# Residual rows read back earlier, final stores on another queue, and unequal last stages in a routed mixture-of-experts layer

### Which function is being tuned?

```python
x1 = x + attention(conditioned(x, W, A, Bm, scalings, adapter))     # 16 heads, causal, 16 x 128 x 256
x2 = einsum('bsi,bio->bso', x1, W2[id]) + b2[id]
top_val, top_idx = top_k(x2 @ router.T + router_bias, 4)
p = softmax(top_val)
for each expert e:                                                  # 16 experts, D = 256
    gate, up = split(x2 @ gate_up[e] + gate_up_bias[e])
    y[e] = ((clip(up) + 1) * min(gate, 7) * sigmoid(1.702 * min(gate, 7))) @ down[e] + down_bias[e]
out = x1 + sum over the 4 chosen experts of p * y[e]
```

### What was edited?

The sixteen `x1` blocks are loaded back into tiles that the attention no longer needs, once TensorE has picked the tiles of the plan (`s_tableT`), and not in the final stages. The final stages load the `y` rows alone; there are seven of two batches and two of one batch. VectorE sums the four `y` rows in place and adds the kept `x1`, batch by batch. ScalarE issues the nine stores, each when VectorE is done with its stage, and waits for them.

```diff
-STAGES = 8
-SB = B // STAGES
+STAGE_BATCHES = (2, 2, 2, 2, 2, 2, 2, 1, 1)
+STAGES = len(STAGE_BATCHES)
+STAGE_FIRST = tuple(sum(STAGE_BATCHES[:n]) for n in range(STAGES))
...
+        x1_kept = ([kM_flat[:, i * H:(i + 1) * H] for i in range(8)] + halves(WoT)
+                   + [t[:].rearrange("p c t -> p (c t)") for t in xT] + [t[:] for t in xrow + b2])
...
             for par in range(2):
                 sp.wait_ge(s_x1_stored[par], 16 * (B // 2))
+            sp.wait_ge(s_tableT, 1)
+            for b in range(B):
+                sp.dma_start(x1_kept[b], out[b * S:(b + 1) * S]).then_inc(s_x1_back, 16)
+
             sp.wait_ge(s_kept[0], 16 * ((NT + 1) // 2))
             sp.wait_ge(s_kept[1], 16 * (NT // 2))
             for n in range(STAGES):
-                sp.dma_start(stage_x[n], x_stage[n]).then_inc(s_sum_in[n], 16)
-                sp.dma_start(stage_y[n].rearrange("p b j h -> p b (j h)"), y_stage[n].rearrange("p b j h -> p b (j h)"))\
-                    .then_inc(s_sum_in[n], 16)
-            for n in range(STAGES):
-                sp.wait_ge(s_sum_done, 3 * (n + 1))
-                sp.dma_start(x_stage[n], stage_x[n]).then_inc(s_sum_out, 16)
-            sp.wait_ge(s_sum_out, 16 * STAGES)
+                lo, hi = STAGE_FIRST[n] * S * TOPK, (STAGE_FIRST[n] + STAGE_BATCHES[n]) * S * TOPK
+                sp.dma_start(stage_y[n].rearrange("p b j h -> p b (j h)"),
+                             y_rows[lo:hi].rearrange("(b p j) h -> p b (j h)", p=128, j=TOPK)).then_inc(s_sum_in[n], 16)
...
+            for n in range(STAGES):
+                act.wait_ge(s_total, n + 1)
+                lo, hi = STAGE_FIRST[n] * S, (STAGE_FIRST[n] + STAGE_BATCHES[n]) * S
+                act.dma_start(out[lo:hi].rearrange("(b p) h -> p b h", p=128), stage_y[n][:, :, 0]).then_inc(s_sum_out, 16)
+            act.wait_ge(s_sum_out, 16 * STAGES)
...
+            dve.wait_ge(s_x1_back, 16 * B)
             for n in range(STAGES):
-                dve.wait_ge(s_sum_in[n], 32)
+                dve.wait_ge(s_sum_in[n], 16)
                 dve.tensor_tensor(out=stage_y[n][:, :, 0:2], in0=stage_y[n][:, :, 0:2], in1=stage_y[n][:, :, 2:4], op=ALU.add)\
                     .then_inc(s_sum_done, 1)
-                dve.wait_ge(s_sum_done, 3 * n + 1)
-                dve.tensor_tensor(out=stage_x[n], in0=stage_x[n], in1=stage_y[n][:, :, 0], op=ALU.add).then_inc(s_sum_done, 1)
-                dve.wait_ge(s_sum_done, 3 * n + 2)
-                dve.tensor_tensor(out=stage_x[n], in0=stage_x[n], in1=stage_y[n][:, :, 1], op=ALU.add).then_inc(s_sum_done, 1)
+                dve.wait_ge(s_sum_done, 2 * n + 1)
+                dve.tensor_tensor(out=stage_y[n][:, :, 0], in0=stage_y[n][:, :, 0], in1=stage_y[n][:, :, 1], op=ALU.add)\
+                    .then_inc(s_sum_done, 1)
+                dve.wait_ge(s_sum_done, 2 * n + 2)
+                for i in range(STAGE_BATCHES[n]):
+                    m = dve.tensor_tensor(out=stage_y[n][:, i, 0], in0=stage_y[n][:, i, 0], in1=x1_kept[STAGE_FIRST[n] + i],
+                                          op=ALU.add)
+                m.then_inc(s_total, 1)
```

More of the change, by code:

```diff
@@ L138, in adaln_attn_moe @@
         be = sb("be", [128, E * BE])
-        table = kM[:].rearrange("p c h t -> p (c h t)")[:, 0:TK * 256].rearrange("c (k p two) -> c k p two", k=TK, two=2)
+        kM_flat = kM[:].rearrange("p c h t -> p (c h t)")
+        table = kM_flat[:, 0:TK * 256].rearrange("c (k p two) -> c k p two", k=TK, two=2)
         zrow = xb
@@ L170, in adaln_attn_moe @@
         weight_of = halves(WkT)[1][:, 0:NTP]
-        staged = We[:].rearrange("p (n s) -> p n s", n=STAGES)
-        stage_y = [staged[:, i, 0:SB * TOPK * H].rearrange("p (b j h) -> p b j h", b=SB, j=TOPK) for i in range(STAGES)]
-        stage_x = [staged[:, i, SB * TOPK * H:SB * (TOPK + 1) * H].rearrange("p (b h) -> p b h", b=SB) for i in range(STAGES)]
+        y_width = TOPK * H
+        stage_y = [We[:, first * y_width:(first + n) * y_width].rearrange("p (b j h) -> p b j h", b=n, j=TOPK)
+                   for first, n in zip(STAGE_FIRST, STAGE_BATCHES)]
+        x1_kept = ([kM_flat[:, i * H:(i + 1) * H] for i in range(8)] + halves(WoT)
+                   + [t[:].rearrange("p c t -> p (c t)") for t in xT] + [t[:] for t in xrow + b2])
         bank = [ps(f"bank{i}") for i in range(8)]
@@ L217, in adaln_attn_moe @@
         s_sum_in = [sem(f"sums_loaded{i}") for i in range(STAGES)]
+        s_x1_back = sem("x1_loaded_back")
         s_sum_done = sem("sums_done")
+        s_total = sem("totals_done")
         s_sum_out = sem("sums_stored")
@@ L343, in _ @@
             sp.dma_start(table.rearrange("c k p two -> c k (p two)"), table_by_col).then_inc(s_table, 16)
-            x_stage = out[0:ROWS].rearrange("(n b p) h -> n p b h", b=SB, p=128)
-            y_stage = y_rows[0:ROWS * TOPK].rearrange("(n b p j) h -> n p b j h", b=SB, p=128, j=TOPK)
             for par in range(2):
                 sp.wait_ge(s_x1_stored[par], 16 * (B // 2))
+            sp.wait_ge(s_tableT, 1)
+            for b in range(B):
+                sp.dma_start(x1_kept[b], out[b * S:(b + 1) * S]).then_inc(s_x1_back, 16)
             sp.wait_ge(s_kept[0], 16 * ((NT + 1) // 2))
```

### What does the profiler show before the change?

One profiled execution on the slowest core, in us unless ns is written; L12 is line 12 of the kernel. 1 busy time (PEld: TensorE's weight loads), 2 busy tenths in 40 slices (PEclk: granted clock), 3 DMA queues, 4 the chain that ended last, 5 costly groups with the idle time before them and its releaser, 6 DMA issues.

```text
span 592.9 us, 11606 instructions
## 1 busy us (share of the span) xinstructions
PE 547.2 (92%) x2870; PEld 378.1 (64%) x2871; DVE 391.6 (66%) x1099; ACT 244.4 (41%) x705; POOL 293.1 (49%) x275
## 2 busy tenths in 40 slices
PE   9999999999999999999989999999999999999300
PEld 4777777888777788877435666666666666666200
DVE  0556665555666655567415788888888888888376
ACT  2565555566555555665203333333333333333100
POOL 2321455544445554445435666666666667664200
PEclk9999999999999999999989999999999999999755
DMA  6704765645656444433012222222222222221399
GB/s 203 239 26 129 144 135 87 135 133 114 129 135 144 127 86 134 127 104 129 19 28 71 88 86 91 84 85 88 87 90 83 87 85 90 88 88 58 111 410 370
DMA packets 39319, 70.42 MB, mean 119 GB/s; under 512 B 9906, under 2 KB 25266, under 8 KB 39282
## 3 DMA queue, kind: packets, MB, share of 16 engines
q1 hardware_dynamic: 29666, 49.39, 29.8%
q0 software_dynamic: 9632, 20.79, 11.2%
HBM read 53.18 MB, written 17.24 MB: 119 GB/s over the span
## 4 chain that ended last, share of the span: by engine, by line
PE 89%; DMA 4%; SPq 2%; DVE 2%; issue 1%; ACT 1%; POOL 0%; POOLq 0%; DVEq 0%; ACTq 0%
PE bank L667 23%; PE bank L682 11%; PE bank L550 9%; PE bank L536 9%; PE bank L520 5%; PE bank L543 5%; PE bank L437 3%; PE bank L513 3%; PE bank L675 3%; PE bank L660 3%; PE bank L461 3%; PE bank L475 2%; PE bank L527 2%; PE bank L514 2%; DMA We<-y_rows 2%; SPq L352 2%
## 5 line engine op out<-in xcount | busy, mean ns | idle before, releaser
L667 PE MATMUL bank<-We,PT 128*128 x316 | 148.8, 593 | 0.3 <-ACT PT L777 0.3
L379 POOL TENSOR_TENSOR kM<-kT,small 128x1024 f32<-128x1024 f32 x32 | 60.0, 1896 | 136.1 <-ACT kT L730 136.1
L419 POOL DMA_INDIRECT y_rows<-WqT,WkT x79 | 79.3, 1004 | 62.6 <-DVE WqT L1009 36.7
L717 ACT ACTIVATE P<-P,nmax 128x128 f32<-128x128 f32 x256 | 82.7, 394 | 5.8 <-DVE nmax L817 5.3
L682 PE MATMUL bank<-We,PT 128*128 x316 | 81.5, 380 | 1.5 <-ACT PT L790 1.5
L999 DVE TENSOR_TENSOR P<-bank,be 128x512 f32<-128x512 f32 x79 | 54.6, 691 | 39.8 <-PE bank L667 39.5
L777 ACT ACTIVATE PT<-bank 128x256 f32<-128x256 f32 x79 | 30.3, 384 | 122.2 <-PE bank L660 122.2
L667 PEld LDWEIGHTS bank<-We,PT 128*128 128x128 f32 x316 | 53.9, 190 | 38.3 <-issue 38.3
L388 POOL DMA_INDIRECT slot_table<-pairs,slot_row x64 | 62.1, 971 | 28.3 <-issue 21.8
L550 PEld LDWEIGHTS bank<-vaug,PT 128*128 128x128 f32 x512 | 62.2, 192 | 11.4 <-ACT PT L724 11.3
L536 PE MATMUL bank<-kM,qT 128*128 128x512 f32 x128 | 66.5, 603 | 0.0
(11 more groups left out here) (118 smaller groups left out, 820.6 us busy)
## 6 DMA issues: line engine op xcount, KB each, us to landing
We<-in_experts SPq DMA_DIRECT2D x16, 768.0 KB, 6.5
We<-y_rows SPq DMA_DIRECT2D x8, 1024.0 KB, 11.8
be<-in_expert_biases SPq DMA_DIRECT2D x16, 384.0 KB, 9.2
W<-in_W SPq DMA_DIRECT2D x16, 256.0 KB
xT<-in_xT SPq DMA_DIRECT2D x16, 128.0 KB
xrow<-in_x SPq DMA_DIRECT2D x16, 128.0 KB
b<-in_b SPq DMA_DIRECT2D x16, 128.0 KB
out_rows<-x SPq DMA_DIRECT2D x16, 128.0 KB, 5.3
```

The costliest lines, as they stand in the source:

```text
L379: pool.tensor_tensor(out=kM[:, c], in0=kT[:, c, :].unsqueeze(1).broadcast_to([128, CH, S]), in1=kmask[:].unsqueeze(2).broadcast_to([128, C ...
L419: pool.indirect_dma_start(out=y_rows, out_offset=bass.IndirectOffsetOnAxis(ap=row_of[:, t:t + 1], axis=0), in_=yb[t % 2][:], in_offset=Non ...
L667: m = pe.matmul(GU[par][:], xgT[par][:, c * 128:(c + 1) * 128], We[:, bass.ds(e * WE + c * 2 * D, 2 * D)], start=(c == 0), stop=(c == C - 1))
L717: m = act.activation(P[:, g, n, :], P[:, g, n, :], ACT.Exp, bias=nmax[:, g, n:n + 1])
```

### What were the times without the change?

| What | Value |
|---|---|
| time, median of 3 runs | 594.73 us (594.2 to 595.43) |
| the profiled execution: its time, its span | 594.68 us, 592.9 us |
| PE busy | 547.2 us (92%) |
| DVE busy | 391.6 us (66%) |
| ACT busy | 244.4 us (41%) |
| POOL busy | 293.1 us (49%) |
| `We<-y_rows`, issued by SyncE | 8 transfers, 1024.0 KB each |
| `We<-out_rows`, issued by SyncE | 8 transfers, 256.0 KB each |
| `out_rows<-We`, issued by SyncE | 8 transfers, 256.0 KB each |

### Did it help?

New time over old: 0.9957, so close to no change.

The changed kernel takes 592.19 us (median of 7 runs, 591.29 to 593.66) against 594.73 us for the kernel before; the ratio is 0.9957 with a 95% interval of 0.9941 to 0.9973. Its profiled execution took 592.19 us, with a span of 590.4 us, 2.5 us shorter than the 592.9 us before.

A forecast was written before the change was run, and what follows sets the result against it. PE was taken to bound the expert tiles, and transfers at 403 to 409 GB/s the final sums, with DVE nearly level after the change. 594.7 - 3.0 (final sums) + 0.5 (first tiles) = 592.2 us, range 590.4 to 593.8.

The forecast's parts named there:

- The removed bytes: Final sums: 2.1 MB of residual rows leave the transfers, at 406 GB/s about 5.2 us less.
- DVE nearly level with the transfers: Final sums: a two-batch stage costs DVE about 2.7 us, 22 us in all, nearly as long as the transfers.
- The end: Final sums: last addition near 586.8 us and end near 590, 3 us earlier than 592.9.
- the last store: End of the final sums: short additions, issue and last store, with 3.2 us from last addition to end before.
- the way to a slower end: Early loads delay first tiles by 3 us or more, competing stores hold back last reads: 595.5 us; slower 0.03.
- The start of the expert tiles: First expert tiles: residual loads, released about 1 us ahead of the first gather, share its engines; 0.5 us charged.

### Why was the prediction right, and where its steps were off?

**The main cause.** The kernel gains 2.5 us because 2.1 MB of residual rows no longer pass through the final stretch, which transfers bound at some 406 GB/s. With these loads put back into the final stages and all else of the change kept, the kernel took 596.66 us, slower than the 594.77 us of the kernel before beside it; with the loads moved early and nothing else but the additions that belong to them, it took 590.74 us. Only the early loads gain; the rest of the change gives part of it back.

**The removed bytes: right.** The forecast took 2.1 MB at 406 GB/s as 5.2 us off the transfers. Between the kernel with the loads in the stages and the changed kernel, which differ in this alone, the final stretch went from 36.06 to 30.3 us: 5.8 us. Between the kernel before and the one with nothing but the early loads, both with the stores behind all loads, it went from 33.83 to 28.97 us: 4.9 us.

**DVE nearly level with the transfers: right.** The forecast put a stage of two batches at 2.7 us of additions; 2.66 us was measured, with 0.76 us for the two additions of 256 columns (0.36 us each had been estimated). In the changed kernel DVE runs back to back for four stages and then waits 0.33 to 0.43 us for each of three loads. With the stores behind the loads and eight equal stages, DVE never waits after the first landing: it has become the limit.

**The end: right in sign, small in size.** A gain of 3 us was forecast in the final sums and 3.5 us measured (33.8 to 30.3 us from the first load's issue). The term that was mis-sized is the last store, taken as 3.2 us from the last addition to the end, as before; for one batch it took about 2.2 us (588.19 to 590.4). The 3.2 us of the kernel before were not the time of one store: after its last addition had ended (589.66) the stores behind the loads still moved 383 GB/s, and what is left after 591.2 us is 1.7 us.

```profile
589.66:591.20 1.54, 0.00 (x0) 0.00 (x0) 0.00 (x1) 0.00 (x0) 0.00 (x0) 0.50 1.09 383
591.20:592.90 1.70, 0.00 (x0) 0.00 (x0) 0.00 (x0) 0.00 (x0) 0.00 (x0) 0.50 0.38 133
```

The last two numbers of a row are the DMA share and GB/s; in the changed kernel it is 60 GB/s after the last addition, as only one store is left. Against this 1.0 us, the last addition ended 0.4 us later than forecast (28.1 us after the first load's issue and not 27.7).

**The second queue: a missing cost.** The changed kernel issues its stores from ScalarE, each as soon as its stage is added, and not behind all loads on SyncE's queue. The forecast named stores that compete with loads only as the way to a slower end and charged nothing for it in the sum. With eight equal stages and the early loads, the stores on ScalarE's queue made the final stretch 30.65 us; on SyncE's queue, behind the loads, 28.97 us. The times were 592.03 and 590.74 us. The rate hardly differs, 410 and 417 GB/s from 561.5 to 576 us: an early store takes the place of a load that DVE is about to need. The Trainium skill, DMA: Bandwidth & Descriptors, Issuing engines are not separate DMA queues, says that transfers issued from several engines run on the same 16 DMA engines and interleave, so that a second issuing engine saves only issue time. By that rule nothing is gained here by the queue itself, and the traces agree: one queue gave 403 to 409 GB/s in the kernel before, two gave 405 to 411 in the changed one. The same page of the Trainium skill, Queues, rings and completion order, says that each DMA engine takes turns between the queues that have work. That fits the four waits for loads of 0.23 to 0.43 us that DVE has with the second queue and not with the stores behind the loads.

**The two short stages: little.** Stages of 2,2,2,2,2,2,2,1,1 batches and not eight of two shorten the final stretch by 0.35 us (30.65 to 30.3), which the times can't tell apart (592.03 and 592.19 us). The last store is shorter, but the two stages need 2 x 1.5 us of additions where one of two batches needs 2.66.

**The start of the expert tiles: the size was about right, the gather that pays was another.** The forecast charged 0.5 us, holding that PE starts as soon as the first gather lands, with hardly any slack, and that the residual loads, released about 1 us ahead of that gather, delay it. They were issued 1.85 us ahead (307.36 and 309.21 us). From the index work to the first transposes it took 5.05 us, and 5.04 before: no delay that shows, since PE's filler products (products that nobody uses) run until about then, 6.17 us from 307.10. By estimate from the kernel before, where the first gather was issued at 308.90 us, gathers landed 2.8 us after their issue and the transposes began at 312.80, it had 1.1 us of slack. What came late was the second gather, for which PE waited 1.25 us; before, it did not wait. It brings the rows of the second tile, but PE transposes these ahead of the first tile's products, so both tiles came later. In all, 0.73 us were lost from the index copy to the first final load. The three kernels with loads released at this point took 251.77 to 252.07 us for this part, the kernel before and the one with the loads in the final stages 251.30 and 251.31. With the residual loads released at 342.8 us and not at 307.4 us, the second gather's issue to its use fell from 4.25 to 2.81 us, and the kernel took 590.36 us. Part of that gain is a higher clock in the profiled execution of that kernel, so the price of the early release is known as 0.5 to 0.8 us from the traces, not from the difference of the times.

So the sum came out at the measured 592.2 us partly by luck, as errors cancel: the end gained half a microsecond more than forecast, the expert tiles lost 0.2 us more, and by 0.3 us the profiled executions differ before the change acts.

### What carries over to other kernels?

In a stretch that transfers bound, count the bytes in it, and move those that are known earlier into a stretch where the transfers idle; release them only once the gathers at that stretch's start, for which PE waits, have landed, which is worth 0.5 to 0.8 us here. A second queue for stores gave no extra bandwidth here (405 to 411 GB/s, and 403 to 409 with one): behind the loads the stores held up nothing that DVE needed, beside them they delayed the loads that it needed next, which cost 1.7 us of the final stretch. Once the bytes are gone, read the timeline again, as the engine that consumes them may be the next limit. Smaller last stages gained little here.

### What did the runs show of the hardware beyond this?

Filler products don't always keep TensorE at its full clock. In the changed kernel PE ran fillers, waited 2.42 us for the plan's table, and ran on at 1.00 until 307 us; the granted clock then fell while 20 more fillers ran, and from 308 to 310 us it was 0.50, the lower level of 1.2 GHz. These 20 took 6.17 us. After a wait of 1.83 us, in the kernel whose residual loads were released later, the clock stayed at 1.00 (2.4 GHz), and the same 20 took 4.48 us. The two rows from 308 to 310 us, the changed kernel first (PE's clock is the third number from the end):

```profile
308.00:310.00 2.00, 2.00 (x6) 0.75 (x5) 0.29 (x2) 0.00 (x0) 0.79 (x1) 0.50 0.36 97
308.00:310.00 2.00, 2.00 (x11) 0.87 (x9) 0.00 (x0) 0.00 (x0) 1.70 (x2) 1.00 0.19 55
```

In the first case the fillers themselves stood in the way of the first tile: its transposes began at 313.11 us, as the fillers ended. In the second the fillers ended at 310.3 us, and PE waited 0.43 us for the gather. In the kernel before and the three other kernels, after waits of 1.95 to 2.16 us, it was 0.50 from 308 to 310 us as well. Whether the shorter wait was the reason is not shown, as there is one trace of each kernel and no kernel that changes this wait alone.
